# A recurrence block whose second product is made in token order, with the residual added by an identity product

## The edit

The second product is no longer made with features on the partitions. The GELU's output and `outT` become the stationary operands: for each 128 tokens one product of `outT` with the identity and one of `g1` with `w2s` are accumulated into the same bank, in token order. `w2`, `block_sum` and `yT` go. The second bias is folded into `obias`, so `outT` holds `out + w2_b`, and the first bias is lessened by `w1s` times `w2_b`, which a new one-column product and one small VectorE operation provide. `w1` now alternates between two banks, and the orders on TensorE, ScalarE and VectorE are written anew.

```diff
-        ps_1 = [bank[4]] * (NBLK - 1) + [bank[0]]
-        ps_2 = [bank[5]] * (NBLK - 1) + [bank[1]]
+        ps_1 = [bank[4], bank[5]]
...
+            link(G.tensor_tensor(bm[:], bm[:], w2b_c, ALU.add))
...
-                S.activation(g1[:, k % 2, :], ps_1[k][:, :], ACT.Gelu, bias=w1b_c[:, 0:1]).then_inc(g1_ready, 1)
+                S.activation(g1[:, k % 2, :], ps_1[k % 2][:, :], ACT.Gelu, bias=w1b_shift[:, 0:1]).then_inc(g1_ready, 1)
...
+            V.tensor_tensor(w1b_shift[:], w1b_c, ps_mb[:, CH:CH + 1], ALU.subtract)
...
-            def block_sum(k):
-                dve.wait_ge(w2_done, k + 1)
-                if k >= 2:
-                    dve.wait_ge(yT_done, k - 1)
-                V.scalar_tensor_tensor(out=yT[:, k % 2, :], in0=ps_2[k][:, :], scalar=w2b_c[:, 0:1],
-                                       in1=outT[:, k % 4, :], op0=ALU.add, op1=ALU.add).then_inc(y_ready, 1)
...
+            mm(ps_mb[:, CH:CH + 1], w1s, w2b_c, start=True, stop=True)
...
-            def w2(k):
+            def rows_y(k):
 
                 pe.wait_ge(g1_ready, k + 1)
-                if 0 < k < NBLK - 1:
-                    pe.wait_ge(y_ready, k)
-                mm(ps_2[k][:, :], w2s, g1[:, k % 2, :], start=True, stop=True).then_inc(w2_done, 1)
...
                 for q in range(HALF):
-                    fin = tr(ps_y[k % 2][:, q * P:(q + 1) * P], yT[:, k % 2, q * P:(q + 1) * P], ident[:])
-                fin.then_inc(yT_done, 1)
+                    tok = slice(q * P, (q + 1) * P)
+                    mm(ps_y[k % 2][:, tok], outT[:, k % 4, tok], ident[:], start=True, stop=False)
+                    fin = mm(ps_y[k % 2][:, tok], g1[:, k % 2, tok], w2s, start=False, stop=True)
+                fin.then_inc(y_done, 1)
...
             w1(0)
             carried(2)
-            w2(0)
             w1(1)
             carried(3)
-            w2(1)
+            inputs(4)
             rows_y(0)
             w1(2)
-            inputs(4)
+            inputs(5)
             rows_y(1)
-            w2(2)
             w1(3)
-            inputs(5)
+            inputs(6)
             rows_y(2)
-            w2(3)
-            inputs(6)
             carried(4)
             inputs(7)
+            rows_y(3)
             carried(5)
             w1(4)
-            rows_y(3)
             carried(6)
-            w2(4)
             w1(5)
             carried(7)
             rows_y(4)
-            w2(5)
             w1(6)
             rows_y(5)
             w1(7)
-            w2(6)
-            w2(7)
             rows_y(6)
```

More of the change, by code:

```diff
@@ L140, in lru_moe @@
         bm = sb("bm", [P, 1])
+        w1b_shift = sb("w1b_shift", [P, 1])
         obias = sb("obias", [P, CH])
@@ L191, in lru_moe @@
         blk = sb("blk", [P, 8, COLS])
-        outT, g1, yT = blk[:, 0:4, :], blk[:, 4:6, :], blk[:, 6:8, :]
+        outT, g1 = blk[:, 0:4, :], blk[:, 4:6, :]
         early = blk[:, :, :].rearrange("p a b -> p (a b)")
@@ L275, in lru_moe @@
         g1_ready = sem("g1_ready")
-        w2_done = sem("w2_done")
-        y_ready = sem("y_ready")
-        yT_done = sem("yT_done")
+        y_done = sem("y_done")
         ytok_ready = sem("ytok_ready")
@@ L644, in evict_o @@
                 if b >= 4:
-                    act.wait_ge(y_ready, b - 3)
+                    act.wait_ge(y_done, b - 3)
                 S.activation(outT[:, b % 4, :], ps_o[b % 4][:, :], ACT.Identity,
@@ L654, in gelu @@
                 if k >= 2:
-                    act.wait_ge(w2_done, k - 1)
-                S.activation(g1[:, k % 2, :], ps_1[k][:, :], ACT.Gelu, bias=w1b_c[:, 0:1]).then_inc(g1_ready, 1)
+                    act.wait_ge(y_done, k - 1)
+                S.activation(g1[:, k % 2, :], ps_1[k % 2][:, :], ACT.Gelu, bias=w1b_shift[:, 0:1]).then_inc(g1_ready, 1)
             def evict_y(k):
-                act.wait_ge(yT_done, k + 1)
+                act.wait_ge(y_done, k + 1)
                 S.copy(s_blk(k), q3(ps_y[k % 2][:, :])).then_inc(ytok_ready, 1)
@@ L683, in _ @@
             evict_o(4)
+            evict_y(3)
             evict_o(5)
             gelu(4)
-            evict_y(3)
             evict_o(6)
@@ L958, in _ @@
             scan(1)
-            block_sum(0)
             dve.wait_ge(bcH_ready, 1)
@@ L962, in _ @@
             rotate_back(1, 0)
-            block_sum(1)
+            rotate_back(1, 1)
             block_stats(0)
-            rotate_back(1, 1)
-            block_sum(2)
-            block_stats(1)
             lower_carry(0)
             lower_carry(1)
-            block_sum(3)
+            block_stats(1)
             block_stats(2)
@@ L973, in _ @@
             block_stats(3)
-            block_sum(4)
-            block_sum(5)
             block_stats(4)
-            block_sum(6)
-            block_sum(7)
             copy_xs(0)
@@ L1078, in _ @@
                 mm(ps_m[:, l * D:(l + 1) * D], w[:, 1, :], gw[:, 1, :], start=False, stop=True)
+            pe.wait_ge(par_in, 16)
+            mm(ps_mb[:, CH:CH + 1], w1s, w2b_c, start=True, stop=True)
             mm(ps_mb[:, 0:CH], gw[:, 0, :], lamb[:, 0, :], start=True, stop=False)
@@ L1125, in w1 @@
                     pe.wait_ge(rot_ready, 1)
-                if 0 < k < NBLK - 1:
-                    pe.wait_ge(g1_ready, k)
-                mm(ps_1[k][:, :], w1s, outT[:, k % 4, :], start=True, stop=True).then_inc(w1_done, 1)
-            def w2(k):
+                if k >= 2:
+                    pe.wait_ge(g1_ready, k - 1)
+                mm(ps_1[k % 2][:, :], w1s, outT[:, k % 4, :], start=True, stop=True).then_inc(w1_done, 1)
+            def rows_y(k):
                 pe.wait_ge(g1_ready, k + 1)
-                if 0 < k < NBLK - 1:
-                    pe.wait_ge(y_ready, k)
-                mm(ps_2[k][:, :], w2s, g1[:, k % 2, :], start=True, stop=True).then_inc(w2_done, 1)
-            def rows_y(k):
-                pe.wait_ge(y_ready, k + 1)
                 if k == 0:
@@ L1210, in down @@
                     pe.wait_ge(down_in, 16)
-                    pe.wait_ge(y_ready, NBLK)
                 else:
```

## The computation

```python
out = out2[0] - out2[1] + o                      # from the recurrence
y = jax.nn.gelu(out @ w1_w + w1_b, approximate=False)
y = y @ w2_w + w2_b + out
mean = jnp.mean(y, axis=-1, keepdims=True)
var = jnp.var(y, axis=-1, keepdims=True)
y = (y - mean) * jax.lax.rsqrt(var + LN_EPS) * ln_g + ln_b
```

## Where the time went without the edit

| what | value |
|---|---|
| median of 3 runs | 186.67 us (185.64 to 188.31) |
| the profiled execution's own time | 183.96 us |
| its span in the trace | 182.2 us |
| TensorE matmuls busy | 164.6 us (90%) |
| VectorE busy | 117.0 us (64%) |
| ScalarE busy | 82.1 us (45%) |
| GpSimd busy | 108.1 us (59%) |
| TensorE's share of the chain that ended last | 77% |

### One profiled run, no edit

How to read it: one execution, slowest core, us unless ns; L and a number is a source line. 1 busy time by engine, 2 the same in 40 slices (tenths; PEclk the granted TensorE clock), 3 DMA queues, 4 the chain that set the end, 5 groups by cost and what they waited for, 6 DMA issues and landing times.

```text
span 182.2 us, 3889 instructions
## 1 busy us (share of the span) xinstructions
PE 164.6 (90%) x1123; PEld 138.5 (76%) x1123; DVE 117.0 (64%) x435; ACT 82.1 (45%) x174; POOL 108.1 (59%) x175
## 2 busy tenths in 40 slices
PE   0188999999999999999899999999999999998771
PEld 0087999888743578754899999999999999972560
DVE  2978667899999994136765656656566565310491
ACT  3779975100074631457544444544445444430141
POOL 6889988267778777782038687754544545462000
PEclk9999999999999999999999999999999999999697
DMA  6999970001111112814276766677676665001996
GB/s 193 356 295 254 247 293 7 0 30 45 45 45 45 54 56 66 263 64 107 79 232 198 211 202 203 193 209 219 188 222 214 201 197 161 29 27 45 289 338 249
DMA packets 26692, 29.01 MB, mean 159 GB/s; under 512 B 3616, under 2 KB 18594, under 8 KB 26544
## 3 DMA queue, kind: packets, MB, share of 16 engines
q1 hardware_dynamic: 21936, 23.24, 44.2%
q0 software_dynamic: 2272, 4.27, 6.6%
q10 hardware_dynamic: 2464, 1.25, 2.4%
HBM read 19.75 MB, written 9.45 MB: 160 GB/s over the span
## 4 chain that ended last, share of the span: by engine, by line
PE 77%; POOL 6%; DMA 5%; DVE 3%; issue 3%; ACT 2%; SPq 1%; POOLq 0%
PE bank L1202 19%; PE bank L1215 18%; PE bank L1012 6%; PE bank L1014 6%; PE bank L1013 6%; PE bank L1135 4%; PE bank L1128 3%; DMA xn<-gate_rows 3%; PE bank L1112 3%; PE bank L1191 2%; PE bank L1145 2%; PE bank L1030 2%; POOL xn L472 2%; PE bank L1029 2%; PE bank L1242 2%
## 5 line engine op out<-in xcount | busy, mean ns | idle before, releaser
L557 POOL DMA_INDIRECT gate_rows<-rot,token x39 | 38.3, 982 | 37.6 <-DVE rot L949 31.7
L543 POOL DMA_INDIRECT sorted_rows<-xn,slot x32 | 33.7, 1054 | 13.9 <-issue 9.4
L1202 PE MATMUL bank<-xsT,up_t 128*128 128x128 f32 x312 | 41.3, 276 | 0.4 <-issue 0.3
L1215 PE MATMUL bank<-down_w,hT 128*128 x312 | 41.2, 276 | 0.2 <-issue 0.2
L1202 PEld LDWEIGHTS bank<-xsT,up_t 128*128 128x128 f32 x312 | 37.9, 192 | 0.9 <-DVE token L943 0.9
L1215 PEld LDWEIGHTS bank<-down_w,hT 128*128 128x128 f32 x312 | 37.9, 192 | 0.4 <-issue 0.4
L704 ACT ACTIVATE hT<-bank 128x512 f32<-128x512 f32 x39 | 23.3, 597 | 28.1 <-PE bank L1202 28.1
L949 DVE SCALAR_TENSOR_TENSOR rot<-th,bank 128x128 f32<-128x128 f32 x39 | 11.2, 287 | 30.0 <-ACT th L707 30.0
L646 ACT ACTIVATE blk<-bank,obias 128x512 f32<-128x512 f32 x8 | 5.5, 686 | 27.4 <-PE bank L1112 18.6
L707 ACT ACTIVATE th<-bank 128x128 f32<-128x128 f32 x39 | 10.8, 277 | 12.7 <-PE bank L1215 11.2
L919 DVE SCALAR_TENSOR_TENSOR s_sb<-s_sb,frstd,b_row 128x128 f32<-128x128 f32 x32 | 11.3, 352 | 1.1
(11 more groups left out here) (203 smaller groups left out, 317.8 us busy)
## 6 DMA issues: line engine op xcount, KB each, us to landing
up_t<-w_dram SPq DMA_DIRECT2D x39, 256.0 KB
xs_in<-sorted_rows SPq DMA_DIRECT2D x39, 66.0 KB, 3.3
sorted_rows<-fill SPq DMA_DIRECT2D x4, 594.0 KB, 9.1
x_sb<-x_dram SPq DMA_DIRECT2D x8, 256.0 KB, 3.8
down_w<-w_dram SPq DMA_DIRECT2D x1, 2048.0 KB, 12.7
out_dram<-x_sb SPq DMA_DIRECT2D x6, 256.0 KB, 2.7
xn<-gate_rows SPq DMA_DIRECT2D x8, 128.0 KB, 5.5
xn<-gate_rows ACTq DMA_DIRECT2D x8, 128.0 KB, 5.6
```

The source lines that it names most:

```text
L543: G.indirect_dma_start(out=xs_dram, out_offset=bass.IndirectOffsetOnAxis(ap=slot[:, n:n + 1], axis=0), in_=xn[:, n, :], in_offset=None).th ...
L557: G.indirect_dma_start(out=gate_dram, out_offset=bass.IndirectOffsetOnAxis(ap=token[:, t:t + 1], axis=0), in_=gate[:, t % GRING, :], in_of ...
L1202: last = mm(ps_up[t % 2][:, c * P:(c + 1) * P], up_t[:, t % URING, c * P:(c + 1) * P], xsT[:, t % 2, :], start=True, stop=True)
L1215: last = mm(dst, hT[:, t % RING, c * P:(c + 1) * P], down_w[:, bass.ds(e + c * D, D)], start=(c == 0), stop=(c == HC - 1))
```

## Expected

The prediction took TensorE to set the pace from 57 us to the expert loop. TensorE work grows by 3.9 us and 1.0 us of waits comes back, so 2.9 us more: 189.5 us, range 187.8 to 191.3.

## On the chip

The kernel now needs 1.9% more time.

The changed kernel takes 189.44 us against 185.72 us, the medians of 20 executions each: a ratio of 1.019 (95% interval 1.0148 to 1.0232), so slower, with an interval that reaches over the 2% line. The ratio leaves out executions that ran slow. The profiled execution took 189.14 us and its span is 187.4 us.

The account below looks back on a forecast made before the run.

Parts of the forecast that it names:

- More work on TensorE, 3.9 us: Over eight blocks before the expert loop, 14.2 us of f32 products plus some 0.1 us for bias replace 10.4 us removed.
- Waits given back, 1.0 us: Before the expert loop, TensorE regains what the chain through VectorE cost it, together 1.0 us.
- 0.26 us at the first second product: The first block's second product took 1.12 us where a fed one takes 0.86; the 0.26 us comes back.
- 0.49 us of idle time: TensorE's idling near the end of the blocks, mostly behind VectorE's 0.76 us sum; 0.49 us comes back.
- 0.22 us of late transposes: Transposes after the idle time near the end took 0.66 us where 0.44 would do; 0.22 us comes back.
- the sum: The forecast's addition of TensorE waits regained before the expert loop: 0.26, 0.49 and 0.22 us, together 1.0 us.
- the end of the chain through VectorE: In the blocks before the expert loop, TensorE no longer waits on VectorE's steps; 1.0 us comes back.
- The bias product, 0.1 us: The added one-column product for the bias costs TensorE some 0.1 us.
- The forecast difference: Whole kernel: 3.9 us of added TensorE work less 1.0 us regained, 2.9 us more, slower inside 2%.
- The transfers only shift: The transfers, and the end after the expert loop, move in time only; no cost was counted for them.

## Review

### Why the prediction came out

The prediction was 189.5 us, slower but within 2%; measured were 189.44 us against 185.72 us. The main cause is the one it named: TensorE is busy without a break where the change acts, and the change gives it more passes than it takes away. The stretch from the first carried product to the first expert product (the stage) grew from 38.67 to 40.80 us, by 2.13 us, and was 40.80 us again in a second trace of the changed kernel.

**More work on TensorE, 3.9 us: right.** The forecast took 16 recorded passes a block at the pace of the expert loop, 1.78 us, for 0.86 and 0.44 us removed. One block took 1.79 us. Eight blocks at that rate add 3.9 us. With the transposes of the kernel before made twice, 3.5 us of passes and nothing else, the stage grew by 2.6 us and the kernel took 188.04 us against 185.70 us: added passes alone slow this stage. The f32 product with the identity costs 0.22 us for 128 columns and the transpose that it stands in for 0.11 us, though both only move data. The Trainium skill, "FP8 and Floating Point Precision", section "TensorE Precision Notes", lists true FP32 as four passes through the array. The trace agrees: four times 128 columns at 2.4 GHz are 0.213 us, and 0.22 us was measured; the transpose takes half of that.

**Waits given back, 1.0 us: the step that missed.** The forecast took 0.26 us at the first second product, 0.49 us of idle time and 0.22 us of late transposes. The stage grew by 2.13 us and not by 3.9, so about 1.75 us came back. TensorE's starts in the kernel before show it. The first second product began 0.37 us after the products ahead of it should have been through (four records from 53.37 us, 0.43 us each where they are fed) and ran 0.10 us long: 0.47 us, where the sum had 0.26. The pieces between 81.50 and 85.76 us ran 0.38 us long in all, and the sum had nothing for them. Before the last transposes there was 0.33 us, of which it had the 0.17 us of idle time. From there to the first expert product it was 0.98 us for 0.44 us of transposes, and these 0.54 us it had in full. Together that is 1.72 us. The forecast also put the 0.49 us of idle time mostly behind VectorE's last sum; 0.17 us of it stood there and 0.32 us before the first expert product. The idle column counts what runs late as busy: in the whole stage it shows 0.69 of the 1.72 us.

**What brought it back: put too narrowly.** The prediction credited the end of the chain through VectorE, and named the new order only as what keeps the GELU from being waited for. With a VectorE copy of 0.43 us put back between GELU and product the stage stayed at 40.80 us. So the new order, in which other products stand between a block's GELU and its use, covers such a step. The merging of second product and transposes also takes one round trip out of each block; which of the two does more was not separated.

**The bias product, 0.1 us: too small.** In the trace with the VectorE copy the clock stayed full ahead of the stage, and the stretch from the first chunk sum to the stage took 20.89 us there, against 20.49 us in the kernel before. Some 0.2 us of the 0.4 us lie in the small products among which the new one stands. The rest lies in the 42 chunk-sum products behind them: 9.88 us (from 32.86 us) against 9.70 us (from 32.35 us). Every trace with the bias part has 9.88 us, also that of the kernel before with the bias part alone, and the two traces without it have 9.70 us; why they go by more slowly is open. The bias part alone in the kernel before took 185.98 us against 185.62 us (ratio 1.0023, 0.9967 to 1.0079), which fits 0.4 us but does not prove it.

**The total: partly by luck.** The forecast difference was 2.9 us on a median of 186.67 us; with more executions the kernel before takes 185.72 us, and the difference is 3.7 us (from the ratio's interval, 2.7 to 4.3 us). The start was 0.95 us too high and the difference 0.8 us too small, and the two nearly cancelled in the 189.5 us. The traces explain 2.13 and 0.4 us, 2.5 us. About 1.2 us is open (0.2 to 1.8 us by the interval). It is neither in the stage nor in the expert loop, which repeated to 0.05 us in the kernel before, the changed one and its repeat. What varies from trace to trace is the half clock: ahead of the stage it cost the changed kernel's two traces 1.6 and 2.4 us (22.47 and 23.31 us against 20.89), and on the last products 1.7 us (4.56 against 2.87 us). But the kernel before has such stretches too: in its own trace near the end, and with the bias part added also ahead of the stage. And the executions of either kernel with almost none of it (mean granted clock 0.997 or more) stand 3.7 us apart in span too, about 181.5 and 185.1 us, two executions of each. With a transpose in place of each identity product one execution (0.996) had a span of 181.7 us, which the 0.4 us of the bias part and its stage of 38.52 us account for: there the microsecond is not missing, but one execution does not tell where it went. So the clock is not shown to be the reason, and the last microsecond stays unexplained.

**"The transfers only shift": true here, with little to spare.** Without the identity products, 64 passes fewer, the kernel still took 186.53 us, no faster than before: GpSimd's 32 scatters of rows, with the last transfer and load behind them, end only at 89.2 us in that trace, and TensorE waited 3.3 us for them. With a transpose in place of each identity product, 32 passes fewer, the same wait ended at 88.45 us and the stage was 38.52 us. In the kernel before, the last scatter began at 79.85 us; the 4.8 us from there to the first transpose of rows, as in the trace with a transpose for the identity product (83.66 to 88.45), put the first tile at about 84.6 us, and TensorE came to it at 86.2 us. That is an estimate from two traces, and it says that in the kernel before the two chains were less than two microseconds apart.

### What to carry to other kernels

Where one engine is busy without a break, price a change by that engine's passes: a VectorE step of 0.43 us put back into each block's chain cost nothing under the new order, while an f32 product with the identity cost TensorE twice the transpose that it replaced. To find what a hand-off really costs, compare starts of neighbouring pieces with what a fed piece takes; the idle column showed 0.69 of 1.72 us here. Before trying to shorten such a stage, look for the other chain that ends where it ends: in the changed kernel 3.6 us of passes taken out gave 2.3 us and 7.1 us gave 2.5 us, because GpSimd's scatters ended no earlier.

### What the runs showed of the hardware

The granted clock fell to its lower level, 1.2 GHz, while TensorE was busy for 4.00 of 4.00 us: from about 29 to 33 us in one trace of the changed kernel, 28 to 35 us in the other, and near there in three more of the eight traces, while it stayed full there in the other three. It fell at the end of, or within 1.5 us behind, a run of products with only 8 and 16 moving columns (0.11 us apart), and rose again under products of 512 and 128 columns. The kernel before did not show it in its trace; with the bias part added it did, though the fall, at 30.0 us, came before the added product ran. So one trace does not tell whether a kernel has it. The Trainium skill, "TensorE: Matmul & The Clock Gate", Part 1, "What's actually happening", ties the lower rate to an idle engine; by these rows an engine that the profile calls busy can have it too. The two states that the Trainium skill names there, 1.2 and 2.4 GHz, are the 0.5 and 1.00 of the traces.

The load of an f32 stationary operand takes 0.19 us, and a product of 128 columns with a new one every time went by in 0.22 us for its two loads and passes: the loads ran beside the products without a gap.
